# Coordinates in partition bands, one distance product per step, and a rearranged step tail

**Profiler page.** One profiled execution on the slowest core, in us unless ns is written; L12 is line 12 of the kernel. 1 busy time (PEld: TensorE's weight loads), 2 busy tenths in 40 slices (PEclk: granted clock), 3 DMA queues, 4 the chain that ended last, 5 costly groups with the idle time before them and its releaser, 6 DMA issues. The chain is left out here.

```text
span 629.2 us, 14939 instructions
## 1 busy us (share of the span) xinstructions
PE 573.1 (91%) x4922; PEld 511.0 (81%) x4922; DVE 455.2 (72%) x964; ACT 478.6 (76%) x1550; POOL 474.1 (75%) x342
## 2 busy tenths in 40 slices
PE   3666799999999999999999999999999999999893
PEld 2555688889898888888898988888888988879792
DVE  3583577787887878787878878777878878775532
ACT  2384696969797897969697878969696978869431
POOL 6948196978979696978889796969789796952233
PEclk9766799999999999999999999999999999999997
DMA  6928191826445281917354362918263443700000
GB/s 204 219 75 176 39 199 35 201 59 177 89 135 116 101 167 33 227 41 181 70 163 94 126 135 74 194 33 209 58 170 82 146 88 107 146 18 19 2 18 17
DMA packets 51532, 69.85 MB, mean 111 GB/s; under 512 B 4537, under 2 KB 38992, under 8 KB 47280
## 3 DMA queue, kind: packets, MB, share of 16 engines
q1 hardware_dynamic: 51504, 69.50, 45.8%
HBM read 48.32 MB, written 20.97 MB: 110 GB/s over the span
## 5 line engine op out<-in xcount | busy, mean ns | idle before, releaser
L533 ACT ACTIVATE prob<-prob,minus_max 128x128 f32<-128x128 f32 x512 | 198.2, 396 | 11.0 <-DVE minus_max L773 11.0
L412 POOL TENSOR_TENSOR prob<-prob,neg 128x1024 f32<-128x1024 f32 x64 | 157.9, 2467 | 5.0
L408 POOL TENSOR_TENSOR prob<-adj_t,we 128x1024 f32<-128x1024 f32 x64 | 124.0, 1938 | 15.0 <-PE ps_t L1076 10.3
L533 ACT ACTIVATION_READ_ACCUMULATOR prob<-prob,minus_max 128x1 f32 x512 | 100.0, 195 | 0.0
L773 DVE TENSOR_REDUCE minus_max<-prob 128x8 f32<-128x1024 f32 x64 | 77.8, 1215 | 1.2
L1076 PE MATMUL ps_t<-ident,prob 128*128 128x128 f32 x512 | 70.9, 283 | 0.6 <-ACT probT L544 0.6
L544 ACT ACTIVATE probT<-ps_t 128x512 f32<-128x512 f32 x128 | 69.0, 594 | 0.5 <-PE ps_t L1076 0.5
L731 DVE TENSOR_TENSOR prob<-ps_s,prob 128x1024 f32<-128x1024 f32 x48 | 57.8, 1204 | 13.4 <-PE ps_s L987 13.2
L471 POOL TENSOR_TENSOR late<-ghn,late 128x512 f32<-128x512 f32 x16 | 25.6, 1599 | 53.9 <-issue 51.3
L1076 PEld LDWEIGHTS ps_t<-ident,prob 128*128 128x128 f32 x512 | 59.1, 145 | 7.9 <-issue 3.6
L1088 PE MATMUL ps_s<-probT,v_pad 128*32 128x128 f32 x1024 | 40.5, 285 | 15.4 <-ACT probT L544 15.4
(11 more groups left out here) (201 smaller groups left out, 1737.5 us busy)
## 6 DMA issues: line engine op xcount, KB each, us to landing
Q<-qk_dram SPq DMA_DIRECT2D x64, 256.0 KB, 4.6
qk_dram<-q_split SPq DMA_DIRECT2D x16, 512.0 KB, 2.8
qk_dram<-k_split SPq DMA_DIRECT2D x16, 512.0 KB, 3.5
K<-qk_dram SPq DMA_DIRECT2D x32, 256.0 KB, 7.5
K<-qk_dram SPq DMA_DIRECT2D x64, 128.0 KB, 8.1
xt<-in_x_dram SPq DMA_DIRECT2D x16, 256.0 KB, 4.2
adj_t<-in_adj_dram SPq DMA_DIRECT2D x16, 256.0 KB, 2.8
xr<-in_x_dram SPq DMA_DIRECT2D x16, 256.0 KB, 2.8
```

The costliest lines, as they stand in the source:

```text
L408: gp.tensor_tensor(prob[:, b], adj_t[:, parity, b].unsqueeze(1).broadcast_to([P, H, P]), we[:, :].unsqueeze(2).broadcast_to([P, H, P]), AL ...
L412: gp.tensor_tensor(prob[:, b], prob[:, b], neg[:, b].unsqueeze(1).broadcast_to([P, H, P]), ALU.add).then_inc(edge_made, 1)
L533: last = nc.scalar.activation(prob[:, b, h], prob[:, b, h], ACT.Exp, bias=minus_max[:, b, h:h + 1], accum_out=sums[:, b, h:h + 1])
```

**Old kernel.**

| | before |
|---|---|
| median of three runs | 630.16 us |
| the profiled execution, its time | 631.01 us |
| the profiled execution, its span | 629.2 us |
| TensorE (PE) busy | 573.1 us, 91% |
| ScalarE (ACT) busy | 478.6 us, 76% |
| GpSimd (POOL) busy | 474.1 us, 75% |
| VectorE (DVE) busy | 455.2 us, 72% |
| TensorE's longest wait in total | 15.4 us, 16 times, on ScalarE's probT |
| mean granted TensorE clock | 0.957 of full speed |

**Reference program.**

```python
h = jnp.maximum(_layernorm(x, axis=-1), 0.0)
x = x + _L0_gnn_ref(h, adj, adj, ...)      # 8 heads of 16: softmax(q k^T / 4 + edge bias, masked) v, then W_o
h = jnp.maximum(_layernorm(x, axis=-1), 0.0)
# in _L1_gnn_ref, with x = h:
x_conv = relu(bn2(conv17(relu(bn1(conv1(xc))))) + xc)
s = x @ w_se.T + b_se                      # 3 coordinates per node
sq = jnp.sum(s * s, axis=-1)
dist = sq[:, :, None] + sq[:, None, :] - 2.0 * jnp.einsum('bnd,bmd->bnm', s, s)
A = jnp.exp(-dist) * mask
msg = jax.nn.relu(x @ w_msg.T + b_msg)
x_nmp = jnp.einsum('bnm,bmd->bnd', A, msg)
gi = jnp.concatenate([x_conv, x_nmp], axis=-1) @ w_ih.T + b_ih
gh = x @ w_hh.T + b_hh
# r, z, nn_ from gi and gh; the result is (1 - z) * nn_ + z * x, added to the layer's input
```

**Change tried.**

- The coordinate weights are loaded as eight copies of three rows, and 32 columns of them give each graph its own band of 32 partitions: `ps_s3` becomes 128 x 128, made by four fp32 products of 32 output rows each, ahead of the first convolution's product.
- ScalarE writes two 128 x 128 tiles from it, one to SBUF (`coord`) and one scaled to PSUM, ahead of the copies of the Q and K projections. The two 3 x 512 activations and the two row transfers are gone.
- VectorE forms the products and the split parts of the coordinates by nine new operations, some of them with an operand or a result in PSUM, between the message bias and edge block 2. `pick_rows`, run once, makes the columns that choose which row carries what.
- The distances are one fp32r product: U is 128 x 128, and V is block-diagonal in the bands, 128 x 512.
- In a step's tail the order changes on each engine: the last flip and the next group's first scores come earlier, the exponentials of block 0 come ahead of `c_hi`, and `y` is finished behind the second layer norm's moments. On GpSimd the second norm's reciprocal root comes ahead of the first's.
- In the setup one batch of weight blocks is gone, and GpSimd fills fewer tiles.

```diff
+COORDS = 3
+COPIES = 8
+BAND = P // G
...
-        U = sb("U", [P, G, P])
-        V = sb("V", [P, G, P])
+        band = sb("band", [P, BAND])
+        copy = sb("copy", [P, COPIES])
+        kind = sb("kind", [P, 6])
+        pick = sb("pick", [P, 7])
+        coord = sb("coord", [P, P])
+        coord_hi = sb("coord_hi", [P, P], F32R)
+        U = sb("U", [P, P], F32R)
+        V = sb("V", [P, G, P], F32R)
...
-        ps_adjT, ps_s3, ps_v = bank[4], bank[4], bank[5]
+        ps_adjT, ps_v = bank[4], bank[5]
+        ps_s3, ps_scaled, ps_coord, ps_u = (bank[4][:, i * P:(i + 1) * P] for i in range(4))
+        ps_v_side = ps_scaled
...
+                    groups(act, s_full, l)
+                    groups(act, coord_split, l - 1)
+                    nc.scalar.activation(coord[:, :], ps_s3, ACT.Identity, bias=se_bias[:, :])
+                    nc.scalar.activation(ps_scaled, ps_s3, ACT.Identity, bias=pick[:, 6:7], scale=pick[:, 4:5]
+                                         ).then_inc(coord_made, 1)
...
-                    groups(act, s_full, l)
-                    groups(act, dist_full, l - 1)
-                    count(act, v_rows, 32 * l)
-                    for row, f in ((0, ACT.Identity), (32, ACT.Square)):
-                        last = nc.scalar.activation(U[row:row + 3, :, :].rearrange("p b n -> p (b n)"),
-                                                    ps_s3[row:row + 3, :], f, bias=se_bias[row:row + 3, :])
-                    last.then_inc(u_made, 1)
...
                 copy_probT(2)
-                if has(l):
-                    groups(act, nmp_full, l)
-                    groups(act, gin_full, l - 1)
-                    nc.scalar.activation(n_hi[:, :], ps_nmp, ACT.Copy).then_inc(n_hi_made, 1)
+                copy_probT(3)
                 if has(t):
                     groups(act, rden_made, t, G)
                     groups(act, spread_full, t - 1)
                     nc.scalar.activation(rden_wide[:, :, :],
                                          rden[:, :, :].rearrange("p b h -> p (b h)").unsqueeze(2)
                                          .broadcast_to([P, G * H, HD]), ACT.Copy).then_inc(rden_widened, 1)
-                copy_probT(3)
+                if has(l):
+                    groups(act, nmp_full, l)
+                    groups(act, gin_full, l - 1)
+                    nc.scalar.activation(n_hi[:, :], ps_nmp, ACT.Copy).then_inc(n_hi_made, 1)
+                if has(l):
+                    groups(act, ghn_full, l)
+                    groups(act, rg_made, l - 1)
+                    nc.scalar.activation(ghn[:, :], ps_ghn, ACT.Identity,
+                                         bias=vec[:, V_HH + 2:V_HH + 3]).then_inc(ghn_made, 1)
                 if has(t):
                     groups(act, spread_full, t)
                     groups(act, wo_full, t - 1)
                     nc.scalar.activation(aT[:, :], ps_spread, ACT.Copy).then_inc(spread_made, 1)
-                if has(l):
-                    groups(act, ghn_full, l)
-                    groups(act, rg_made, l - 1)
-                    nc.scalar.activation(ghn[:, :], ps_ghn, ACT.Identity,
-                                         bias=vec[:, V_HH + 2:V_HH + 3]).then_inc(ghn_made, 1)
-                    groups(act, y_made, l)
-                    groups(act, gin_full, l - 1)
-                    nc.scalar.activation(c_hi[:, :], y[:, :], ACT.Relu).then_inc(c_hi_made, 1)
...
                 if not opening:
                     exp(p, 0)
+                if has(l):
+                    groups(act, y_made, l)
+                    groups(act, gin_full, l - 1)
+                    nc.scalar.activation(c_hi[:, :], y[:, :], ACT.Relu).then_inc(c_hi_made, 1)
...
+            def pick_rows():
+
+                V_.tensor_reduce(band[:, :], ident[:, :].rearrange("p (b j) -> p j b", b=G), AX_X, ALU.add).then_inc(picks, 1)
...
+                V_.scalar_tensor_tensor(pick[:, 6:7], se_bias[:, :], pick[:, 4:5], pick[:, 5:6], ALU.mult, ALU.add)
...
+                        groups(dve, coord_made, l)
+                        V_.tensor_tensor(ps_coord, coord[:, :], ps_scaled, ALU.mult)
+                        V_.tensor_tensor(coord_hi[:, :], coord[:, :], ps_scaled, ALU.mult).then_inc(coord_split, 1)
+                        groups(dve, coord_split, l)
+                        V_.tensor_scalar(ps_u, ps_coord, kind[:, 1:2], pick[:, 2:3], ALU.mult, ALU.add)
+                        V_.tensor_scalar(ps_v_side, ps_coord, kind[:, 4:5], pick[:, 3:4], ALU.mult, ALU.add
+                                         ).then_inc(coord_picked, 1)
+                        groups(dve, coord_picked, l)
+                        groups(dve, dist_full, l - 1)
+                        V_.scalar_tensor_tensor(U[:, :], coord_hi[:, :].bitcast(F32), pick[:, 0:1], ps_u, ALU.mult, ALU.add)
+                        for b in range(G):
+                            rows = slice(BAND * b, BAND * b + BAND)
+                            last = V_.scalar_tensor_tensor(V[rows, b], coord_hi[rows, :].bitcast(F32), pick[rows, 1:2],
+                                                           ps_v_side[rows, :], ALU.mult, ALU.add)
+                        last.then_inc(uv_made, 1)
...
                 even_columns()
-                if has(l):
-                    groups(dve, n_hi_made, l)
-                    groups(dve, gin_full, l - 1)
-                    V_.tensor_tensor(n_lo[:, :], ps_nmp, n_hi[:, :].bitcast(F32), ALU.subtract
-                                     ).then_inc(n_lo_made, 1)
                 if has(t + 2):
                     moments_1(t + 2, q)
                 if isinstance(t, int) and t == -1:
@@ -852,20 +893,19 @@
                     V_.tensor_tensor(c2_n[:, :, 2:TAPS:2], c2_n[:, :, 1:TAPS - 1:2], c2_n[:, :, 2:TAPS:2],
                                      ALU.add).then_inc(pairs_summed, 1)
                     setup(FIRST_PAIRS, SU)
+                    pick_rows()
                 if not opening:
                     add_edge(p, 0)
+                    row_max(p, 0)
                 if has(t):
                     groups(dve, av_full, t, G)
                     groups(dve, spread_made, t)
                     V_.tensor_tensor(aT[:, :], ps_av, aT[:, :], ALU.mult).then_inc(aT_made, 1)
                 if has(l):
-
-                    groups(dve, conv2_full, l)
-                    groups(dve, odd_res_made, l)
-                    V_.scalar_tensor_tensor(y_halves[:, :, :, 1], ps_pairs, scale12[:, 1:2], odd_res[:, :, :],
-                                            ALU.mult, ALU.add).then_inc(y_made, 1)
-                if not opening:
-                    row_max(p, 0)
+                    groups(dve, n_hi_made, l)
+                    groups(dve, gin_full, l - 1)
+                    V_.tensor_tensor(n_lo[:, :], ps_nmp, n_hi[:, :].bitcast(F32), ALU.subtract
+                                     ).then_inc(n_lo_made, 1)
                 if has(t):
                     groups(dve, wo_full, t)
                     dve.wait_ge(xr_in, t * 16 + 16)
@@ -874,6 +914,12 @@
                 if has(t):
                     groups(dve, x2_made, t)
                     moments(x2[:, q], st2, mv2, stats2, moments2, t, 1)
+                if has(l):
+
+                    groups(dve, conv2_full, l)
+                    groups(dve, odd_res_made, l)
+                    V_.scalar_tensor_tensor(y_halves[:, :, :, 1], ps_pairs, scale12[:, 1:2], odd_res[:, :, :],
+                                            ALU.mult, ALU.add).then_inc(y_made, 1)
                 if has(l):
                     groups(dve, c_hi_made, l)
...
-                        groups(pe, u_made, l)
+                        groups(pe, uv_made, l)
                         groups(pe, v_made, t)
                     count(pe, exp_made, t * G + (b + 1))
                     for k in range(2):
@@ -1121,10 +1167,15 @@
                     hidden(p)
                 if has(l):
                     groups(pe, h2_made, l)
+                    groups(pe, adjT_made, l)
+                    for b in range(G):
+                        last = mm(ps_s3[BAND * b:BAND * b + BAND, :], w_full[:, W_S, 0:BAND],
+                                  h2[:, 1 - q, b * P:(b + 1) * P], start=True, stop=True)
+                    last.then_inc(s_full, 1)
+                if has(l):
+                    groups(pe, h2_made, l)
                     groups(pe, z_tanh_made, l - 1)
                     product(ps_conv1, W(W_C1), h2T, h2_lo_made, l).then_inc(conv1_full, 1)
-                    groups(pe, adjT_made, l)
-                    product(ps_s3, W(W_S), h2T, h2_lo_made, l).then_inc(s_full, 1)
                 if not opening:
                     project(0, p)
                     project(1, p)
@@ -1144,10 +1195,9 @@
                 if has(l):
 
                     groups(pe, odd_made, l)
-                    count(pe, v_rows, l * 32 + 32)
-                    for b in range(G):
```

(114 more changed lines are left out.)

4 lines of the change are left out of this document (removed).

**Estimate beforehand.** TensorE was taken to set the time together with a chain through ScalarE and VectorE. 0.3 to 0.5 us more a step made 5 to 8 us, less about 1 us of setup: 635 us, range 619 to 645.

**After the run.** New time over old: 1.0718, so slower.

| | before | after |
|---|---|---|
| median | 630.21 us (629.86 to 630.67) | 675.66 us (673.52 to 677.12) |
| ratio of the times, 95% interval | | 1.0718 (1.0688 to 1.0748) |
| span of the profiled execution | 629.2 us | 675.3 us |
| TensorE busy | 573.1 us, 91% | 582.9 us, 86% |
| VectorE busy | 455.2 us, 72% | 529.6 us, 78% |

The kernel is 45 us slower. A step is measured from one activation of the r gate on ScalarE to the next; its median over 13 steps is given. Those 13 steps hold 38.0 of the 46.1 us by which the span grew. The first such activation starts at 111.48 us against 104.08, which is 7.4 us more, and the last two steps make up the rest.

What follows compares the result with a forecast made beforehand.

Steps and rivals of the forecast that it cites:

- A slower kernel, as VectorE's insert comes ahead of edge block 2: In each step VectorE's addition of edge block 2 ends about 1.3 us later; chance of a slower kernel 0.58.
- The nine operations take 2.0 us: On VectorE ahead of edge block 2: nine operations at about 0.2 to 0.28 us, with two waits, about 2.0 us.
- The exponentials of block 2 come 0.3 us later: On ScalarE: the later row maximum, with about 1.2 us to spare, and later splits delay these exponentials by 0.3 us.
- TensorE's saving becomes a longer wait: On TensorE: distance product about 0.7 us and coordinates about 0.4 us cheaper, 1.1 us a step, turning into waiting.
- An earlier normalisation helps the next step: Normalisation, whose wait was 1.20 us, comes earlier; counted within the 0.3 us delay of the exponentials.
- The new tail costs 0.2 us a step: In the step's new tail the scores wait for the last probT copies, 0.2 us.
- A setup 1 us shorter: Setup ahead of the steps: about 1 us shorter, taken off the sum of the steps' loss.

**Why the prediction missed the size.**

The main cause of the 45 us is VectorE: nine new operations of 128 elements, 2.99 us in each step, stand in its list ahead of edge block 2, where it had been idle for 0.74 us. With them left out, and the rest of the change kept, the kernel took 649.2 us and not 675.7: 26.5 us of the 45. The rearranged tail, put into the kernel before by itself, cost 11.3 us.

Point by point:

- *A slower kernel, as VectorE's insert comes ahead of edge block 2.* The direction and the place were right. The forecast was 635 us with 645 as the upper bound, from 0.3 to 0.5 us more a step; the kernel took 675.66 us, and the step grew from 34.88 to 37.64 us.
- *The nine operations take 2.0 us.* This term was mis-sized: they take 2.99 us. The two products and the coordinate rows kept near their price (0.28 and 0.35 us), but the two passes with column operands took 0.42 and 0.41 us, and the four writes of V, though of only 32 partitions each, 0.35 us each, as long as a full tile.
- *The exponentials of block 2 come 0.3 us later.* This step failed, and it is the main one: they come 1.74 us later. VectorE's addition of edge block 2 comes 2.88 us later, where 1.3 us was forecast: 0.71 us from the later splits of Q and K, the rest from the insert beyond VectorE's idle time, 2.99 less 0.74 us. The row maximum behind it had about 1.2 us to spare, as forecast. The lateness of the splits was put too low too: 1.3 less 1.2 us leaves 0.2 of the forecast's 0.3 for it, though ScalarE's two new activations stand ahead of them. With these two put behind the copies of the Q and K projections the splits came 0.61 us earlier and the kernel took 666.5 us.
- *TensorE's saving becomes a longer wait.* The saving was real: the coordinates take 0.36 us where they took 0.70 (start to next start), and the distance product 0.43 where it took 0.89, 0.8 us a step where 1.1 was forecast. That it would turn into waiting was right. What the forecast left out is a dependence in the diff: TensorE's first transposition of probabilities now waits for VectorE's last band operation, because VectorE's operands lie in the PSUM bank that it writes. TensorE idles 2.48 us there, 35.0 us in all, and in most steps the convolution products behind it run at a granted clock of 0.50. Yet this is not the main cause: with five taps of the convolution put ahead of that transposition the wait there was 6.5 us in all, the clock behind it stayed up, and the kernel still took 671.4 us. And in the kernel after itself, two steps with the same wait but the full clock took 37.42 and 37.45 us, only 0.2 us less than the median; had all 13 been as short, they would have taken 4.9 us less in sum.
- *An earlier normalisation helps the next step.* It did come earlier, and the gain was lost: released sooner, GpSimd's product of the gate meets VectorE's pass over the z gate, which then takes 1.53 us where it took 0.42 in mid-run. ScalarE's tanh of the candidate starts 4.40 us behind the r gate's activation, before 4.30.
- *The new tail costs 0.2 us a step.* Mis-sized: with nothing but the new order of the tail in the kernel before, a step took 35.54 us and not 34.88, and the kernel 641.8 us, 11.3 us more. Where in the tail most of it is lost stays open.
- *A setup 1 us shorter.* Wrong: the first edge addition starts at 35.43 us and before at 32.07, with 1.9 us between 33.53 and 35.43 for the one-time columns of `pick_rows`; the first r gate is 7.4 us later.

The parts do not add up exactly, as they overlap: leaving out the nine operations gives back 26.5 us, putting the activations behind the copies 9.2 us, the old tail 6.5 us. Of the 7.4 us at the start the new tail without the bands shows 2.5 us and the bands without the new tail 4.4 us.

The behaviour beside GpSimd agrees with the Trainium skill, page "SBUF — State Buffer", section "SBUF: two separate sides": a VectorE operation in a two-port mode, or one with two SBUF inputs beside a GpSimd operation that reads SBUF, shares one pair of ports with GpSimd, and whichever starts first keeps it for the whole instruction. The traces fit that: with all operands in SBUF, single 128x128 operations took 1.93 and 2.45 us beside GpSimd operations of 1.89 and 2.34 us that had started 0.05 and 0.04 us earlier.

**What to carry to other kernels.**

Price an insert by what waits behind it in the engine's list, and not by the engine's mean load: VectorE was busy 72% of the time and had 0.74 us idle at this place. Look at each wait that the diff renames, as much as at the work; an operand moved into a PSUM bank that another engine fills next turns the consumer's order into a wait. When a wait is removed and the time hardly moves, as when the five taps were put ahead of the first transposition, look for the same microseconds in the next wait, and for the engine that has no gap up to there. Where steps of one execution come in two lengths, part them by TensorE's granted clock before taking a median: at full clock a step took 36.8 us with the activations behind the copies and 37.4 without, while the two medians, 37.74 and 37.64, hid this.

**What the runs showed of the hardware.**

- An idle stretch of TensorE of about 2.5 us came with a stretch at a granted clock of 0.50 in 11 of 13 steps of the kernel after, and not in the other two. With ScalarE's two activations behind the copies it was 1.9 us, and the clock fell in 10 of 13 steps; with five taps ahead of the first transposition it was 2.1 us at a later place, and the clock fell in 2 of 13. Waits of 1.4 us (nine operations left out) and of 0.79 us (the kernel before) were followed by none. So the length of the wait does not settle it by itself.
- The half clock behind the first transposition cost 0.2 us a step in the kernel after, where VectorE and ScalarE were the slower chain, and 1.0 us in most steps with the activations behind the copies.
- A VectorE operation on 32 partitions by 128 elements took 0.343 us on average and the same operation on 128 partitions 0.348 us: four bands cost four tiles.
- A VectorE pass over 128x128 in PSUM with two column operands took 0.42 us, while a product of an SBUF and a PSUM tile of that size took 0.28 us.
- The same nine operations took 2.99 us with some of their operands in PSUM and 8.1 us with all of them in SBUF, beside a busy GpSimd.
